# Residual addition and softmax division moved from VectorE to ScalarE and GpSimd in a gated cross-attention block

**Profile.** How to read it: one execution, slowest core, us unless ns; L and a number is a source line. 1 busy time by engine, 2 the same in 40 slices (tenths; PEclk the granted TensorE clock), 3 DMA queues, 4 the chain that set the end, 5 groups by cost and what they waited for, 6 DMA issues and landing times.

```text
span 530.0 us, 13444 instructions
## 1 busy us (share of the span) xinstructions
PE 464.1 (88%) x3196; PEld 410.8 (78%) x3196; DVE 497.1 (94%) x3421; ACT 291.0 (55%) x575; POOL 317.5 (60%) x411
## 2 busy tenths in 40 slices
PE   6776689898989898989899898989898989889960
PEld 4544568797979797978889797979797989788960
DVE  2699999999999999999999999999999999996677
ACT  2335445564665556565756564665656565636552
POOL 4594944484757667583847484757667564625744
PEclk9877778999999999999999999999999999979995
DMA  8422100000000000000000000000000000000224
GB/s 279 135 82 80 41 1 1 2 2 2 0 0 0 0 0 0 0 0 0 0 0 0 0 0 0 0 0 0 0 0 2 2 1 2 1 1 1 81 80 158
DMA packets 12702, 12.64 MB, mean 24 GB/s; under 512 B 1024, under 2 KB 12544, under 8 KB 12672
## 3 DMA queue, kind: packets, MB, share of 16 engines
q1 hardware_dynamic: 12672, 12.29, 7.3%
HBM read 8.10 MB, written 4.19 MB: 23 GB/s over the span
## 4 chain that ended last, share of the span: by engine, by line
DVE 76%; PE 10%; issue 9%; ACT 1%; POOL 1%; DVEq 1%; DMA 1%; SPq 1%; ACTq 0%; POOLq 0%
DVE top L483 25%; DVE neg L489 20%; DVE kept L489 19%; DVE negmin L529 3%; PE s_ps L889 2%; PE g_ps L889 2%; DVE xres L505 2%; DVE xres L597 2%; PE c_ps L1037 1%; DVE rden L545 1%; PE c_ps L1007 1%; DVE st L515 1%; DMA brow<-brows_dram 1%; DVE st L551 1%; PE pt_ps L858 1%
## 5 line engine op out<-in xcount | busy, mean ns | idle before, releaser
L483 DVE MAX8 top<-neg 128x8 f32<-128x77 f32 x1024 | 151.9, 224 | 0.0
L489 DVE MATCH_REPLACE8 neg<-top,neg 128x77 f32<-128x77 f32 x512 | 107.4, 224 | 0.0
L345 POOL TENSOR_TENSOR neg<-neg,negmin 128x1232 f32<-128x1232 f32 x32 | 72.0, 2251 | 58.7 <-DVE negmin L529 58.7
L489 DVE MATCH_REPLACE8 kept<-top,neg 128x77 f32<-128x77 f32 x512 | 106.9, 223 | 0.0
L1007 PE MATMUL c_ps<-vbd,probT 128*128 (+4 forms) x640 | 77.5, 276 | 0.0
L1007 PEld LDWEIGHTS c_ps<-vbd,probT 128*128 128x128 f32 (+1 forms) x640 | 76.5, 194 | 0.7
L939 PE MATMUL s_ps<-kbd,qT 128*128 (+3 forms) x256 | 73.7, 431 | 0.0
L321 POOL TENSOR_SCALAR ve<-mv 128x1 f32<-128x1 f32 x64 | 17.4, 271 | 89.0 <-DVE mv L521 78.8
L644 ACT ACTIVATE probT<-pt_ps,escale 128x512 f32<-128x512 f32 x64 | 44.1, 693 | 37.9 <-PE pt_ps L858 37.9
L939 PEld LDWEIGHTS s_ps<-kbd,qT 128*128 128x128 f32 x256 | 44.5, 196 | 20.6 <-issue 14.3
L694 ACT ACTIVATE kept<-kept 128x1232 f32<-128x1232 f32 x32 | 39.4, 1231 | 26.0 <-DVE kept L489 25.9
(11 more groups left out here) (164 smaller groups left out, 1181.0 us busy)
## 6 DMA issues: line engine op xcount, KB each, us to landing
xres<-x_dram SPq DMA_DIRECT2D x16, 256.0 KB, 2.7
out_dram<-xres SPq DMA_DIRECT2D x16, 256.0 KB, 2.2
hpre<-w_ffn_dram SPq DMA_DIRECT2D x1, 2048.0 KB, 10.2
hpre<-w_attn_dram SPq DMA_DIRECT2D x1, 512.0 KB, 3.9
wa<-w_attn_dram SPq DMA_DIRECT2D x1, 512.0 KB, 5.2
brow<-brows_dram SPq DMA_DIRECT2D x1, 384.0 KB, 4.0
hpre<-ctxT_dram SPq DMA_DIRECT2D x1, 308.0 KB, 3.1
hpre<-mask_dram SPq DMA_DIRECT2D x1, 38.5 KB, 3.5
```

Source lines behind the costliest of these rows:

```text
L345: nc.gpsimd.tensor_tensor(neg[:, v], neg[:, v], negmin[:, v].rearrange("p (h o) -> p h o", o=1) .broadcast_to([P, H, NK]), ALU.add).then_i ...
L483: done = nc.vector.max(top[:, h], neg[:, u, h])
L489: done = nc.vector.match_replace(dst[:, u, h], top[:, h], neg[:, u, h], -BIG)
```

**Timings so far.**

- time, median of 3 runs (us): 532.48 (532.10 to 532.86)
- span of the profiled execution (us): 530.0
- busy over the span: PE, DVE, ACT, POOL (us): 464.1, 497.1, 291.0, 317.5
- busy from 60 to 450 us: PE, DVE, ACT, POOL (us): 364.1, 388.9, 227.4, 236.1
- TensorE's granted clock from 60 to 450 us: 0.98 of full
- chain that ended last: DVE, PE, issue: 76%, 10%, 9%
- existing ScalarE copy of 128x256 out of PSUM (L761), mean of one (ns): 384

**Computes.**

```python
# x (4, 1024, 256), context (4, 77, 256); 16 heads of 16; float32
def xattn(q, k, v, mask):                      # q = layernorm(x), k = v = context
    qh, kh, vh = split(q @ wq.T + bq), split(k @ wk.T + bk), split(v @ wv.T + bv)
    scores = where(mask, qh @ kh.T / 4, min)
    keep the 64 largest of the 77 scores of each row, the others = min
    ctx = softmax(scores) @ vh                 # divided by the softmax's sum
    return ctx @ wo.T + bo

x = x + tanh(g_xattn) * xattn(layernorm(x), context, context, mask)   # the residual
y = layernorm(x)
# gated recurrence over the batch of 4, state c of (1024, 256):
f, i, g = sigmoid(y @ wf.T + c @ uf.T + bf), sigmoid(...), tanh(...)
c = f * c + i * g
x = x + tanh(g_ffn) * tanh(y @ wo2.T + c_final @ uo.T + bo2)
```

**Patch.** ScalarE copies the context with its sums out of c_ps into SBUF (ctx_sb), VectorE takes the reciprocal of the sums from there, and GpSimd multiplies. ScalarE also copies the projection out of o_ps into SBUF (attn_sb), and GpSimd adds it to x. The factor tanh(g_xattn) goes into wo once, in the set-up. GpSimd's residual is the first thing of its slot, ScalarE's copy of the projection the first thing of its own; GpSimd's multiplication comes behind the addition to the scores, ScalarE's copy of the context behind yhat. What reuses c_ps waits for the copy now, not for the division; ctxn has one buffer instead of two, and tgbo takes the place of a row of brow.

```diff
@@ gpsimd
+            def residual(s):
+                at_least(pool, biased, s + 1)
+                hold(pool, held, attn_in, s + 1)
+                nc.gpsimd.tensor_tensor(xres[:, bass.ds(s, 1), :], xres[:, bass.ds(s, 1), :],
+                                        attn_sb[:].rearrange("p (o d) -> p o d", o=1), ALU.add).then_inc(x2_in, 1)
+
+            def normalise(s):
+                at_least(pool, ctx_in_sb, s + 1)
+                at_least(pool, ctxT_ps, s)
+                hold(pool, held, rden_in, s + 1)
+                nc.gpsimd.tensor_tensor(ctxn[:].rearrange("p (h d) -> p h d", d=DH),
+                                        ctx_sb[:].rearrange("p (h d) -> p h d", d=DH + 1)[:, :, 0:DH],
+                                        rden[:].rearrange("p (h o) -> p h o", o=1).broadcast_to([P, H, DH]),
+                                        ALU.mult).then_inc(ctxn_in, 1)
+
             def slot(i, u):
                 t = 2 * i + u
                 k = i - 3
+                if there(t - 2):
+                    residual(t - 2)
                 if u == 0 and there(k, IT):
                     new_state(k)
...
                                             .broadcast_to([P, H, NK]), ALU.add).then_inc(neg_in, 1)
+                if there(t - 1):
+                    normalise(t - 1)
                 if there(t + 3):
...
@@ vector
-                if there(t - 2):
-                    s = t - 2
-
-                    at_least(dve, biased, s + 1)
-                    at_least(dve, attn_ps, s + 1)
-                    nc.vector.scalar_tensor_tensor(xres[:, bass.ds(s, 1), :],
-                                                   o_ps[:, D:2 * D].rearrange("p (o d) -> p o d", o=1),
-                                                   tg[:, 0:1], xres[:, bass.ds(s, 1), :], ALU.mult, ALU.add
-                                                   ).then_inc(x2_in, 1)
...
-                    at_least(dve, ctx_ps, t)
-                    nc.vector.reciprocal(rden[:], cv[:, :, DH]).then_inc(rden_in, 1)
+                    s = t - 1
+                    at_least(dve, ctxn_in, s)
+                    at_least(dve, ctx_in_sb, t)
+                    nc.vector.reciprocal(rden[:], ctx_sb[:].rearrange("p (h d) -> p h d", d=DH + 1)[:, :, DH]
+                                         ).then_inc(rden_in, 1)
...
-                if there(t - 1):
-                    s, v = t - 1, 1 - u
-
-                    at_least(dve, ctxT_ps, s - 1)
-                    at_least(dve, rden_in, s + 1)
-                    nc.vector.tensor_tensor(ctxn[:, v].rearrange("p (h d) -> p h d", d=DH), cv[:, :, 0:DH],
-                                            rden[:].rearrange("p (h o) -> p h o", o=1).broadcast_to([P, H, DH]),
-                                            ALU.mult).then_inc(ctxn_in, 1)
@@ scalar
+                if there(t - 2):
+                    s = t - 2
+                    at_least(act, x2_in, s)
+                    at_least(act, attn_ps, s + 1)
+                    nc.scalar.activation(attn_sb[:], o_ps[:, D:2 * D], ACT.Copy).then_inc(attn_in, 1)
                 if there(t - 1):
...
                                          bias=nm2[:], scale=rs2[:]).then_inc(yhat_in, 1)
+                if there(t - 1):
+                    s = t - 1
+                    at_least(act, ctxn_in, s)
+                    at_least(act, ctx_ps, s + 1)
+                    nc.scalar.activation(ctx_sb[:], c_ps[:, 0:H * (DH + 1)], ACT.Copy).then_inc(ctx_in_sb, 1)
...
+                if u == 1 and slot_is(i, -1):
+                    act.wait_ge(wqo_come, 16)
+                    nc.scalar.activation(wa[:, 1], wa[:, 1], ACT.Identity, scale=tg[:, 0:1]).then_inc(wo_set, 1)
@@ tensor
-                    at_least(pe, ctxn_in, s)
+                    at_least(pe, ctx_in_sb, s)
...
-                    at_least(pe, x2_in, s)
+                    at_least(pe, attn_in, s)
                     at_least(pe, ctxn_in, s + 1)
...
```

More of the change, by code:

```diff
@@ L146, in build @@
         brow = sb("brow", [P, 3, D])
+        tgbo = brow[:, 1]
         gcol = sb("gcol", [P, 2])
         tg = sb("tg", [P, 2])
-        tgbo = sb("tgbo", [P, D])
         ident = sb("ident", [P, P])
@@ L169, in build @@
         rden = sb("rden", [P, H])
-        ctxn = sb("ctxn", [P, 2, D])
+        ctx_sb = sb("ctx_sb", [P, H * (DH + 1)])
+        attn_sb = sb("attn_sb", [P, D])
+        ctxn = sb("ctxn", [P, D])
         ctxnT = sb("ctxnT", [P, 2, KD, P])
@@ L223, in build @@
         mag_in = sem("mag_in")
-        probT_ps, probT_in, ctx_ps, rden_in, ctxn_in = (
-            sem("probT_ps"), sem("probT_in"), sem("ctx_ps"), sem("rden_in"), sem("ctxn_in"))
+        probT_ps, probT_in, ctx_ps, ctx_in_sb, rden_in, ctxn_in = (
+            sem("probT_ps"), sem("probT_in"), sem("ctx_ps"), sem("ctx_in_sb"), sem("rden_in"), sem("ctxn_in"))
+        wo_set, attn_in = sem("wo_set"), sem("attn_in")
         ctxT_ps, ctxT_in, attn_ps, biased, x2_in = (
@@ L351, in slot @@
                     nc.gpsimd.tensor_tensor(xres[:, bass.ds(s, 1), :], xres[:, bass.ds(s, 1), :],
-                                            tgbo[:].rearrange("p (o d) -> p o d", o=1), ALU.add
+                                            tgbo.rearrange("p (o d) -> p o d", o=1), ALU.add
                                             ).then_inc(biased, 1)
@@ L440, in _ @@
             dve.wait_ge(act_set, 1)
-            nc.vector.tensor_scalar(tgbo[:], brow[:, 1], tg[:, 0:1], None, ALU.mult).then_inc(dve_set, 1)
+            nc.vector.tensor_scalar(tgbo, brow[:, 1], tg[:, 0:1], None, ALU.mult).then_inc(dve_set, 1)
             def set_up_keys():
@@ L541, in slot @@
                     sums(0)
-                cv = c_ps[:, 0:H * (DH + 1)].rearrange("p (h d) -> p h d", d=DH + 1)
                 if there(t - 1):
-                    at_least(dve, ctx_ps, t)
-                    nc.vector.reciprocal(rden[:], cv[:, :, DH]).then_inc(rden_in, 1)
+                    s = t - 1
[3 more added lines that the diff above has]
+                                         ).then_inc(rden_in, 1)
                 if there(t + 5):
@@ L915, in out_state @@
                 elif j == 1:
-                    pe.wait_ge(x2_in, T)
+                    pe.wait_ge(attn_in, T)
                 else:
@@ L1020, in slot @@
                     s, v = t - 1, 1 - u
-                    at_least(pe, x2_in, s)
+                    at_least(pe, attn_in, s)
                     at_least(pe, ctxn_in, s + 1)
                     for m in range(KD):
-                        last = nc.tensor.transpose(o_ps[:, m * P:(m + 1) * P], ctxn[:, v, m * P:(m + 1) * P],
+                        last = nc.tensor.transpose(o_ps[:, m * P:(m + 1) * P], ctxn[:, m * P:(m + 1) * P],
                                                    ident[:])
@@ L1028, in slot @@
                     at_least(pe, xT_in, 2 * i + 4)
-                    at_least(pe, ctxn_in, t, T)
+                    at_least(pe, ctx_in_sb, t, T)
                     at_least(pe, gate_done, 4 * k)
@@ L1049, in slot @@
                     at_least(pe, ctxT_in, s + 1)
+                    if slot_is(i, 0):
+                        pe.wait_ge(wo_set, 1)
                     for m in range(KD):
```

**Outcome.** Run time went up by 4.5%.

The changed kernel takes 556.65 us (median of 4 runs, 556.11 to 557.37) against 532.29 us: a ratio of 1.0448, 95% interval 1.0431 to 1.0464. It is slower by 24.4 us; its profiled span is 554.8 us.

The account below looks back on a forecast made before the run. VectorE bounds the old kernel, TensorE close behind; after the change a GpSimd-TensorE loop adds about 1 us in some 14 of 16 pairs, +14 us, and VectorE's 27 us are not cashed: 545 us, range 516 to 556.

Parts of the forecast that it names:

- the loop: GpSimd's list, TensorE's transposes and the next projection close a loop: each pair of tiles about 1 us longer.
- the whole chain: From projection's end through GpSimd's multiplication: transposes at about 294.2 against 293.18; some 14 of 16 pairs, +14 us.
- what VectorE would gain: Residual addition and division leave VectorE, 27.2 us in all; about 505 us if VectorE alone set the time.
- the way to the other side: GpSimd's stretch has more give, TensorE's 1.55 us wait shrinks; two thirds of 27 us come through, 514 us; faster 0.30.

**Why the prediction was right in its way and wrong in its size.**

- **The main cause.** The two operations, 735 and 623 ns on GpSimd, entered an in-order list that closes a loop with TensorE: output projection, ScalarE's copy, residual, state update, low part of yT, inverse deviations, scores, multiplication, transposes, and from these to the next projection. With both cut to one column, and all handoffs kept, the kernel took 535.49 us instead of 556.65: 21 of the 24 us lost. Some 4 of the 21 came through TensorE's clock, which then did not fall; and the loss at the start was not among them, since tile 3 still began its row minimum 5.3 us later than before.
- **Right: the loop.** The forecast closed it from the old trace and got about 1 us for each pair of tiles; 28.41 us became 29.32. From the projection's end to the transposes it counted 12.5 us, and 12.3 were measured (11.5 before). TensorE waits for the multiplied context (0.92 us), as it said, and VectorE's saving is not cashed. It did not name TensorE's other wait, 1.13 us for the low part of yT. It takes both operations: with the residual alone on GpSimd a turn at full clock took 28.27 us, with the division alone 28.74.
- **Wrong: the sum, which was this one term.** "Some 14 of the 16 pairs have the whole chain: +14 us" was taken for the whole (from 532.5 that gives 546.5; the forecast says 545). The term itself came to 9 us, in the ten turns from tile 7 to 27; tiles 3 to 7 and 27 to 31 gave back 1.6. What it put at nothing came to some 16 us: the start (5.4 us: the first residual stood behind a conversion of 9.9 us on GpSimd, and VectorE waited 5.94 us), the drain (6.3 us), and two stretches at the low clock (some 4 us). The range's upper end, 556, just missed 556.65. The start could have been read beforehand: VectorE's first residual ran at 55.96 us, while GpSimd was in that conversion.
- **Wrong: what VectorE would gain.** The forecast counted 15.0 + 12.2 = 27.2 us of busy time and 505 us if VectorE alone set the pace. Leaving the division out of the old kernel took it to 531.53 from 533.22 us (ratio 0.9965), leaving the residual out to 521.82 (0.9786): 13 us added up, half of the count. With and without the division, VectorE took 0.93 us from the reciprocal to the next selection. That the residual counted because it stood among independent instructions fits its 11.4 us, but was not tested apart.
- **Wrong: the way to the other side.** It had two thirds of the 27 us come through, 514 us. With the residual alone on GpSimd the kernel took 545.5 us, with the division alone 537.52, each slower than before; even one-column operations left 535.49.
- **Not seen beforehand:** the residual has a deadline on both sides. Put behind the state update and the low part of yT on GpSimd it freed TensorE from its wait for the low part of yT, but VectorE's statistics then waited over 3 us, TensorE waited 4.70 us for the multiplied context, and the kernel took 614.77 us.
- **Open:** why the clock falls at tiles 16 and 24; and why the drain grew by 6.3 us, of which it is known that it goes with the residual (7.1 us more in the drain with the residual alone on GpSimd, 0.5 with the division alone) and that 2.2 us went when both operations were cut to one column.

**What to carry to other kernels.**

Busy time on the bounding engine need not be worth its length: here 12.2 us of it were worth 1.7, and 15.0 were worth 11.4. Find what stands before and behind the instruction, and leave it out once to see. Before work goes to an engine with slack on average, write out that engine's list in order, with what each item waits for and who waits for it, in the loop, in the first turns and in the drain: GpSimd was 60% busy, and 1.36 us a tile was too much. An operation between a late producer and an early consumer, as the residual here, can have little freedom in another engine's list.

**What the runs showed of the hardware.**

An instruction of 0.38 us on an engine without idle time cost almost nothing, 1.7 us for 32 of them: VectorE was "busy" by the records (290 of 290 us from 110 to 400 us), and the span from reciprocal to selection was 0.93 us with or without it. With it the five records of that span overlap, 1.29 us in 0.93; what fills the span without it was not measured.

On GpSimd an elementwise operation of one column took 0.19 us, of 256 columns 0.62 and 0.74.

TensorE's clock was 1.00 (2.4 GHz) throughout the steady part before, and with the two operations cut to one column. In the changed kernel it fell twice toward 0.5 (1.2 GHz), 0.69 and 0.66 over some 10 us, with 0.50 from 245 to 250 us. Ahead of the first fall TensorE was as busy as a turn earlier (14.98 us from 225 to 240 us, and 14.92 from 195.7 to 210.7). With the residual alone on GpSimd it fell twice as well (0.50 from 185 to 190 us and from 300 to 305). All four falls came behind TensorE's wait for the low part of yT, 1.12 to 1.19 us, but the same wait stood in turns without a fall; with the one-column operations that wait was 0.65 us, and the clock did not fall. After a wait of 4.70 us, with the residual put behind the low part of yT in GpSimd's list, it was 0.56 over the next 6 us, and the query projection took 3.62 us, against 1.89 at full clock in the kernel before. The Trainium skill, page "TensorE: Matmul & The Clock Gate", section "What's actually happening", says that the low state is the default and activity releases it; the fall behind the long wait agrees. The two falls in the changed kernel no run here explains.
